# Constant products on TensorE in the first four scan rounds, and an early load of gelu's table

**Profile.** How to read it: one execution, slowest core, us unless ns; L and a number is a source line. 1 busy time by engine, 2 the same in 40 slices (tenths; PEclk the granted TensorE clock), 3 DMA queues, 4 the chain that set the end, 5 groups by cost and what they waited for, 6 DMA issues and landing times.

```text
span 688.5 us, 18429 instructions
## 1 busy us (share of the span) xinstructions
PE 566.7 (82%) x6129; PEld 464.0 (67%) x6144; DVE 479.2 (70%) x1350; ACT 438.1 (64%) x917; POOL 358.9 (52%) x641
## 2 busy tenths in 40 slices
PE   4979999989978769999389999987887861499990
PEld 2667777767756559999256767755665651499990
DVE  6734688885874655555379999875999976255554
ACT  2732788866853238888157677664886852388872
POOL 6614346655886735666544344223445867266660
PEclk9975699987986779999779999998999995699995
DMA  7739991000000112221650000000000001222217
GB/s 175 210 150 337 300 343 65 1 3 9 18 18 23 36 51 74 72 73 50 198 215 2 2 2 2 2 1 2 2 3 18 26 24 46 54 76 71 71 43 191
DMA packets 42169, 52.66 MB, mean 76 GB/s; under 512 B 11277, under 2 KB 37213, under 8 KB 41789
## 3 DMA queue, kind: packets, MB, share of 16 engines
q1 hardware_dynamic: 33277, 40.04, 19.0%
q0 software_dynamic: 4544, 9.35, 4.1%
q10 hardware_dynamic: 4256, 2.10, 1.2%
HBM read 41.04 MB, written 28.22 MB: 101 GB/s over the span
## 4 chain that ended last, share of the span: by engine, by line
PE 23%; POOL 17%; issue 14%; DVE 13%; DMA 3%; ACT 2%; SPq 0%; POOLq 0%; ACTq 0%; DVEq 0%
POOL yo L1617 10%; PE p_pT L1457 6%; PE p_o L1483 4%; PE p_s L1443 4%; PE p_o L1488 3%; POOL xs L1156 3%; DVE x_prob L1202 2%; POOL to_row L1612 2%; DVE x_inv L1209 2%; DVE x_top L1192 2%; PE p_s L1434 2%; DMA back<-yo 1%; PE p_s L1725 1%; ACT x_pT L1350 1%; DMA xs<-send,x_index 1%
## 5 line engine op out<-in xcount | busy, mean ns | idle before, releaser
L1617 POOL DMA_INDIRECT yo<-context,to_row x78 | 76.2, 977 | 65.1 <-POOL to_row L1612 50.5
L1679 ACT ACTIVATE context<-pack 128x1156 f32 x78 | 90.6, 1166 | 27.6 <-DVE context L1651 17.3
L1725 PE MATMUL p_s<-xT_f,context 128*128 128x128 f32 x624 | 85.6, 282 | 0.0
L1725 PEld LDWEIGHTS p_s<-xT_f,context 128*128 128x128 f32 x624 | 79.1, 199 | 0.0
L1156 POOL DMA_INDIRECT xs<-send,x_index x64 | 64.2, 1003 | 22.1 <-issue 15.9
L1644 DVE TENSOR_SCALAR context<-p_s,context 128x128 f32<-128x128 f32 x156 | 47.5, 346 | 33.8 <-PE p_s L1725 33.8
L1350 ACT ACTIVATE x_pT<-p_pT 128x512 f32<-128x512 f32 (+1 forms) x96 | 48.8, 524 | 27.9 <-PE p_pT L1457 25.6
L1686 ACT ACTIVATE context<-p_s,context 128x128 f32<-128x128 f32 x156 | 47.6, 356 | 20.9 <-PE p_s L1725 11.2
L1457 PE MATMUL p_pT<-sq,x_prob 128*128 128x128 f32 x320 | 54.4, 297 | 6.7 <-ACT x_pT L1350 5.7
L1192 DVE TENSOR_REDUCE x_top<-p_s 128x12 f32<-128x924 f32 (+2 forms) x48 | 47.0, 1006 | 16.1 <-PE p_s L1443 16.0
L1202 DVE TENSOR_TENSOR x_prob<-p_s,x_top 128x768 f32<-128x768 f32 (+2 forms) x96 | 49.9, 575 | 0.1
(11 more groups left out here) (268 smaller groups left out, 1497.8 us busy)
## 6 DMA issues: line engine op xcount, KB each, us to landing
xs<-in_blank SPq DMA_DIRECT2D x2, 8707.5 KB, 43.5
pack<-in_pack SPq DMA_DIRECT2D x16, 578.0 KB, 10.0
context<-xs SPq DMA_DIRECT2D x78, 64.5 KB, 1.8
back<-yo SPq DMA_DIRECT2D x6, 256.0 KB, 5.2
back<-yo ACTq DMA_DIRECT2D x6, 256.0 KB, 5.8
yo<-context,to_row POOLq DMA_INDIRECT x78, 2.2
x<-in_x SPq DMA_DIRECT2D x4, 256.0 KB, 4.3
xs<-send,x_index POOLq DMA_INDIRECT x64, 2.4
```

The source lines that it names most:

```text
L1617: nc.gpsimd.indirect_dma_start(yo[:, :], bass.IndirectOffsetOnAxis(to_row[:, n % NY, :], 0), y[:, n % NY, :], None).then_inc(y_stored[n % ...
L1679: nc.scalar.activation(ws[:, n % NW, :], pack[:, bass.ds(e, 1), :].rearrange("p a w -> p (a w)"), ACT.Copy).then_inc(ws_ready, 1)
L1725: ins = mm(p_h[n % 2][k // 2][:, P * (k % 2):P * (k % 2 + 1)], ws[:, n % NW, P * k:P * (k + 1)], xT[:, n % 2, :], start=True, stop=True)
```

**Timings so far.**

| what | value |
|---|---|
| median of 3 runs | 689.91 us (688.59 to 694.97) |
| the profiled execution's own time | 690.34 us |
| its span in the trace | 688.5 us |
| its mean granted TensorE clock | 0.885 |
| PE busy | 566.7 us (82%) |
| DVE busy | 479.2 us (70%) |
| ACT busy | 438.1 us (64%) |
| POOL busy | 358.9 us (52%) |

**Task.**

```python
def step(params, x):
    z = x @ t_k.T
    y = x @ t_v.T
    grads = jax.grad(loss_fn)(params, z, y)      # loss: mean((z + gelu(z @ W1.T + b1) @ W2.T + b2 - y)**2)
    new_params = tree_map(lambda p, g: stop_gradient(p - LR * g), params, grads)
    out = _recon(new_params, x @ t_q.T)
    return (new_params, out)
_, outs = jax.lax.scan(step, (W1, b1, W2, b2), in_seq)
```

**Modification.** Three things are added. In the opening ScalarE runs one gelu on a column after its last copy, and TensorE runs three products of 512 columns after its last values. In the rotation TensorE gets four new stages in rounds 0 to 3, of two, two, three and one products of 128 by 128 constants: behind `a`, behind `out`, behind `project` and behind `rlogit`. Nothing reads what they write.

```diff
+OPEN_ROUNDS = {b: b for b in range(4)}
-FIRST_PE = ((3, "score"), (0, "aT"), (1, "aq"), (0, "a"), (4, "tp0"), (5, "po"), (0, "eT"), (2, "turn_in"), (1, "gw2"), (4, "tp1"), (1,
-    "out"), (0, "e_"), (0, "dh"), (4, "tp2"), ({0: 21, 1: 23}, "c1"), (8, "rank"), (2, "project"), (0, "g2"), (0, "g1"), (7, "rturn"), (4, "mix"), (0, "g1b"), (7,
-    "rlogit"))
+FIRST_PE = ((3, "score"), (0, "aT"), (1, "aq"), (0, "a"), (OPEN_ROUNDS, "run2"), (4, "tp0"), (5, "po"), (0, "eT"), (2, "turn_in"), (1, "gw2"), (4, "tp1"), (1,
+    "out"), (OPEN_ROUNDS, "run2_"), (0, "e_"), (0, "dh"), (4, "tp2"), ({0: 21, 1: 23}, "c1"), (8, "rank"), (2, "project"), (OPEN_ROUNDS, "run3"), (0, "g2"), (0, "g1"), (7, "rturn"), (4, "mix"), (0, "g1b"), (7,
+    "rlogit"), (OPEN_ROUNDS, "run1"))
...
+            early = sb("early", [P, 1])
...
                         copy(k_ready, k_sb, flat(m["ctx_k"][0], g), p_k[:, 0:GC], g)
+                    nc.scalar.activation(early[:, :], m["col"]("x0_b2"), ACT.Gelu)
...
                         values(p_v[g % 2], p_r[g % 2], mm, firsts[:, g % 2], lasts[:, g % 2], m["w"]("x0_v")).then_inc(v_ready, 1)
+                    for _ in range(3):
+                        mm(p_x[1][:, :], eye, m["sq"][:, 0:4, :].rearrange("p n c -> p (n c)"), start=True, stop=True)
...
+def clock_held(nc, m):
+    def products(n):
+        def run(b, p):
+            for _ in range(n):
+                nc.tensor.matmul(m["p_pT"][:, 0, 0:P], m["eye"], m["w"]("tk"), start=True, stop=True)
+        return run
+    return dict(run1=products(1), run2=products(2), run2_=products(2), run3=products(3))
```

More of the change, by code:

```diff
@@ L347, in _ @@
             def _(pe):
-                staggered(rotation(FIRST_PE, {**ts["tensor"](pe), **x0["tensor"](pe), "c1": c1["tensor"](pe)}))
+                staggered(rotation(FIRST_PE, {**ts["tensor"](pe), **x0["tensor"](pe), "c1": c1["tensor"](pe), **clock_held(nc, m)}))
                 x0["count"](pe)
```

**Effect.** New time over old: 0.9937, so faster.

The kernel takes 0.9937 of the time of before (95% interval 0.9912 to 0.9961), which is 4.3 us of 689.5. The medians of 20 runs each are 687.27 us (679.32 to 694.41) and 689.5 us, only 2.2 us apart, because the ratio leaves out every run over 1.5% above the fastest of its kernel, four of the changed kernel's and none of before's. So the gain is small, 2 to 4 us. The profiled execution took 689.18 us; 13 of its kernel's 20 runs were faster.

The account below looks back on a forecast made before the run. The scan's chain across TensorE, ScalarE and VectorE was taken to set the pace, with TensorE's clock down. Sum: 8 + 1.6 + 1.3 - 2 - 0.6 = 8.3 us off 689.9, giving 681.6 us, 8 times in 10 between 675 and 690.

Parts of the forecast that it names:

- table load: Gelu's table load, 1.28 us between the scan's first product and first gelu, moves to ScalarE's idle opening end: 1.3 us gained.
- the clock to be held in rounds 0 to 3: Scan rounds 0 to 3: unread products hold TensorE's clock at 1.00, shrinking their 31.8 us by a quarter, 8 us.
- the products' own price: Eight added products in each of rounds 0 to 3, placed where TensorE would wait: 0.5 us per round, 2 us lost.
- the scan's chain: Scan round: TensorE's product to ScalarE's gelu, back to TensorE, to VectorE and back, sixteen times, sets the pace.
- a gain of 1.6 us: Scan round 4 should come near round 5's 8.34 us, from 10.10 us: another 1.6 us gained.
- The wide products were charged 0.6 us: End of the opening: three wide products may hold up the barrier, costing 0.6 us.
- Nothing behind takes it back: Behind the changed rounds: nothing waits for a transfer that would take back the 8.3 us gain.
- The slower side: Round 0: clock falls anyway, added products delay each round by 2 us, only the table's 1.3 us is gained: 696 us.
- the likeliest case: Whole kernel: faster by over 1%, chance 0.60.

**Why the time lay in the predicted range and the gain fell short.**

The account that the runs support: the gain is the length of the scan's first five rounds, less what the wide products (three of 512 columns at the end of the opening) hold up the start. A round counts from its first product to the next round's. In the traced executions the five rounds took 41.93 us before and 36.17 after, 5.76 less; the wide products end 1.25 us after VectorE's last work of the opening and delay the barrier by that. 5.76 - 1.25 = 4.5 us, 0.9935 of 689.5; measured 0.9937. The same sum for every kernel, taken from its one traced execution:

| kernel | rounds 0 to 4, us | less than before | held-up start | sum as a ratio | measured (95%) |
|---|---|---|---|---|---|
| table load alone | 40.93 | 1.00 | 0 | 0.9985 | 0.9982 (0.9936 to 1.0028) |
| table load and wide products | 41.00 | 0.93 | 1.25 | 1.0005 | 1.0025 (0.9986 to 1.0065) |
| all products, no table load | 38.22 | 3.71 | 1.25 | 0.9964 | 0.9978 (0.9941 to 1.0015) |
| the whole change | 36.17 | 5.76 | 1.25 | 0.9935 | 0.9937 (0.9912 to 0.9961) |
| the whole change, round 3's last wait filled | 34.63 | 7.30 | 1.25 | 0.9912 | 0.9890 (0.9832 to 0.9947) |
| the whole change without the wide products | 35.03 | 6.90 | 0 | 0.9900 | no interval; medians 687.54 and 691.91, 0.9937 |

Each sum lies in the measured interval where there is one, but this is a weak test. The intervals are 3 to 8 us wide, and what follows the five rounds, the same instructions in every kernel, took between 604.0 and 608.4 us in the traced executions. That sum and measured ratio agree to 0.0002 for the whole change is luck.

The main cause is the clock in rounds 0 to 3, held by the products inside the rounds: taking these away lengthens the five rounds from 36.17 to 41.00 us and the time from 0.9937 to 1.0025 of before's, with intervals that lie apart, and the granted clock goes from 1.00 to 0.50 within round 0. The Trainium skill, page "TensorE: Matmul & The Clock Gate", Part 1, says that a hardware monitor sets the clock by how busy TensorE has been recently; the trace agrees, with 0.50 where the waits of round 0 were left empty and 1.00 where they were filled.

Point by point:

- The prediction took the clock to be held in rounds 0 to 3. It was: the products there took 0.41 us instead of 0.64.
- It estimated 8 us for that, a quarter of those rounds, less 2 us for the products' own price: 6. Rounds 0 to 3 went from 31.83 to 25.58 us, 6.25 in all, of which 1.26 is the table load (round 0, 6.30 to 5.04 us with the load alone). That leaves 5.0. The prediction did allow for the parts of the other engines, which shrink by nothing (in round 2 the 3.14 us from ScalarE's copy of the product `a` to VectorE's `da` stayed 3.14); the quarter was still too much. It also charged the products too much: most of them run in that same wait. A charge is seen for the one at a round's end, which sits between `w1n`, the new weights from VectorE, and the next first product: in rounds 0 and 1 that product starts 0.30 to 0.36 us after `w1n` has ended, before 0.05. At an estimated 0.3 us for each of the four rounds, from that difference, the clock gave 6.2 us, a fifth instead of a quarter.
- It took the scan's chain to set the pace of every round. In rounds 0 and 1 it does, and there the clock gave less: round 0 took 5.12 us, 0.08 more than with the load alone, and round 1 5.31 instead of 6.17. Rounds 2 and 3 gave 2.07 and 2.14 us. In round 2 before, `w1n` had ended 2.98 us ahead of the next first product, and TensorE's own ten score products stood between; they took 2.84 us before and 1.63 after. Round 3's ten took 1.64 us instead of 2.84. So about half of the 5.0 us is TensorE's own work at the end of rounds 2 and 3.
- It gave round 4 a gain of 1.6 us (the two round lengths that it names, 10.10 and 8.34, differ by 1.76), with the clock already up when that round starts. This step failed. Round 4 took 10.59 us instead of 10.10, because the clock had fallen at 68 us, after a wait at the end of round 3 that had only one added product ahead of it. With four more there the clock stayed up and round 4 took 8.74 us, 1.36 less than before.
- The table load was to win 1.3 us; alone it took 1.26 us from round 0, and the time was 0.9982 of before's. The load lasted 1.28 us. The Trainium skill, page "ScalarE: Activation LUTs", section "What ACT_TABLE_LOAD costs", has the same 1283 ns and adds some 1380 ns of drain; before the change gelu started 1.29 us after the load's start, on a ScalarE that had been idle for 4.46 us, so no such wait showed behind the load.
- The wide products were charged 0.6 us; they cost 1.25, and nothing shows that they brought anything. Without them, one traced execution held the clock through the same rounds.
- "Nothing behind takes it back" is open. In the two traced executions the lead is 5.25 us at the sixth round's first product, 3.8 us at the first expert product (254.2 and 250.4 us), and 1.2 us at the end, so most of it was lost. The lower clock fell in other slices there; that this took the lead is not shown. Over many runs 4.3 us arrive by the ratio and 2.2 us by the medians.
- The slower side (the clock falls in round 0 all the same, 696 us) did not come with the whole change. Its first half did come where the table load was left out: the clock fell in round 0, which took 6.93 us. It was up again by round 1, and the kernel took 0.9978 of the time of before.

The predicted 681.6 us was 8.3 us below the 689.9 of before; 4.3 were measured, so the time lay in the range, but the likeliest case, faster by over 1%, did not come. The range of 675 to 690 us also held the time of before, so that the time lay in it says little for the sum. The two terms that were too large are round 4 (1.6 forecast, -0.5 measured) and the shrinking of rounds 0 to 3 (6 forecast with the products' price, 5.0 measured); the held-up start adds 0.65.

**What to carry to other kernels.**

Where TensorE sits in a chain with other engines and its granted clock is down, products that nothing reads, put into its waits, can pay: look in the timeline for the stretches of a round in which another engine has the chain, since there they cost the least. About half of the gain lay where TensorE's own work is the longest part of a round, here the scores at its end (1.63 us instead of 2.84). A wait left open can undo it: here one did for the round behind it (10.59 us instead of 8.74). What is queued ahead of a barrier must end before the last engine arrives, or it delays all of them. With runs that scatter by 15 us, sum up the stretch that changed from the trace, and let many runs say whether it arrives at the end.

**What the runs showed of the hardware.**

The idle time before the scan was 2.43 us in three kernels, and the clock had fallen at the scan's first product in one of them (0.60 us for that product) and not in the other two (0.38 us). So the same gap can end either way. In one of these two the rounds had no added products, and the clock fell within round 0; in the other they had them, and it held to the end of round 3.

A fall within the filled rounds need not last: where the table load was back on the path, the clock fell in round 0 and was up again at round 1's first product (0.41 us). Without products in the rounds it stayed at 0.50 up to round 4.

The spread within one kernel goes with the clock: of the 20 runs of the changed kernel the six with a mean clock of 0.913 or more took 679.3 to 685.2 us, the eight with 0.905 to 0.907 took 685.8 to 690.0 us.
